# Token loads and row stores moved between the q and the k stores in the projection

**Profiler page.** The page is one execution under the profiler, slowest core; times in us unless marked ns, Lnnn a source line. Parts: engine busy times, 40 slices in busy tenths (PEclk is TensorE's granted clock), DMA queues, the critical chain, the costliest instruction groups (busy, mean ns, idle before and its releaser), DMA issues. The chain is left out here.

```text
span 1073.2 us, 27693 instructions
## 1 busy us (share of the span) xinstructions
PE 959.5 (89%) x7688; PEld 912.7 (85%) x7688; DVE 846.3 (79%) x2206; ACT 769.1 (72%) x2031; POOL 427.8 (40%) x633
## 2 busy tenths in 40 slices
PE   4876798999999999999984999999999999999995
PEld 3765687989898989998984999989999999899995
DVE  5655499877888888888863898888888888888885
ACT  4553487888989898989862766666667767667673
POOL 4000012424242424242443455555555555556555
PEclk9997899999999999999996999999999999999998
DMA  3766722181818182727323312222212223221210
GB/s 126 251 234 208 228 79 61 46 190 32 192 53 191 52 186 56 179 80 156 95 88 124 69 31 34 42 36 42 29 26 41 44 42 46 39 31 36 35 21 20
DMA packets 73892, 95.78 MB, mean 89 GB/s; under 512 B 15357, under 2 KB 48768, under 8 KB 73728
## 3 DMA queue, kind: packets, MB, share of 16 engines
q1 hardware_dynamic: 56640, 77.96, 26.5%
q0 software_dynamic: 17216, 17.40, 10.2%
HBM read 63.44 MB, written 35.53 MB: 92 GB/s over the span
## 5 line engine op out<-in xcount | busy, mean ns | idle before, releaser
L903 ACT ACTIVATE weights_qkv<-weights_qkv,low 128x256 f32<-128x256 f32 (+1 forms) x512 | 242.2, 478 | 33.6 <-DVE low L713 33.3
L1282 ACT ACTIVATE hid<-ps_experts,b_s 128x256 f32<-128x256 f32 x312 | 131.1, 473 | 143.1 <-PE ps_experts L1347 131.2
L1000 PE MATMUL ps_attend<-pt,v_m 128*128 128x192 f32 (+1 forms) x1536 | 203.2, 282 | 2.0 <-DVE pt L724 0.2
L724 DVE TENSOR_TENSOR pt<-ps_attend,pt 128x512 fp32r<-128x512 f32 (+1 forms) x256 | 158.8, 621 | 51.2 <-ACT pt L916 51.1
L1000 PEld LDWEIGHTS ps_attend<-pt,v_m 128*128 128x128 f32 x1536 | 188.4, 191 | 4.0 <-issue 4.0
L667 POOL MEMSET v_m<- 128x128 f32 x128 | 27.2, 212 | 374.7 <-PE ps_attend L1000 260.2
L1362 PE MATMUL ps_experts<-w_hi,h_hi 128*128 128x256 f32 x624 | 176.4, 283 | 0.0
L1347 PE MATMUL ps_experts<-xgt_hi,w_hi 128*128 128x256 f32 x624 | 174.1, 279 | 1.7 <-DVE xgt_lo L1212 1.7
L1347 PE MATMUL ps_experts<-xgt_hi,w_lo 128*128 128x256 f32 x624 | 173.8, 279 | 0.0
L1347 PE MATMUL ps_experts<-xgt_lo,w_hi 128*128 128x256 f32 x624 | 173.8, 278 | 0.0
L1362 PE MATMUL ps_experts<-w_hi,h_lo 128*128 128x256 f32 x624 | 173.1, 277 | 0.0
(11 more groups left out here) (163 smaller groups left out, 2146.9 us busy)
## 6 DMA issues: line engine op xcount, KB each, us to landing
weights_qkv<-in_w SPq DMA_DIRECT2D x15, 1024.0 KB, 7.6
weights_qkv<-in_x SPq DMA_DIRECT2D x16, 512.0 KB, 4.2
qk_hi<-weights_qkv SPq DMA_DIRECT2D x16, 512.0 KB, 3.7
qk_lo<-weights_qkv SPq DMA_DIRECT2D x16, 512.0 KB, 4.5
q_st<-qk_hi SPq DMA_DIRECT2D x128, 64.0 KB, 2.9
k_st<-qk_hi SPq DMA_DIRECT2D x128, 64.0 KB, 2.9
xn_rows<-weights_qkv SPq DMA_DIRECT2D x8, 512.0 KB, 5.8
k_st<-qk_lo SPq DMA_DIRECT2D x64, 64.0 KB, 2.9
```

Source lines behind the costliest of these rows:

```text
L724: v.tensor_tensor(lo[:, f:l], ps[:, bank_t[h], 0:l - f], hi[:, f:l].bitcast(F32), ALU.subtract).then_inc(s_plo, 1)
L903: ins = act.activation(wt[:, ring, at_tile(i)], wt[:, ring, at_tile(i)], ACT.Exp, bias=low[:, ring, i:i + 1], scale=-1.0, accum_out=total[ ...
L1000: ins = pe.matmul(ps[:, bank_o, o:o + z - a], v_m[:, ring, vv, t, :], w[:, a:z], start=(j == 0 and t == 0 and p == 0), stop=(j == HC - 1 a ...
L1282: ins = act.activation(hid[:, n % 2, j], ps[:, bank_h[n], j * ROWS:(j + 1) * ROWS], ACT.Relu, bias=b1[:, ds(e * FC + 2 * n + j, 1)])
```

**Timings so far.**

| | before |
|---|---|
| median of 3 runs | 1067.14 us (1064.76 to 1067.25) |
| profiled execution, its own time | 1074.94 us |
| its span in the trace | 1073.2 us |
| TensorE (PE) busy | 959.5 us (89%) |
| VectorE (DVE) busy | 846.3 us (79%) |
| ScalarE (ACT) busy | 769.1 us (72%) |
| GpSimd (POOL) busy | 427.8 us (40%) |
| DMA queue of SP | 77.96 MB, 26.5% of the 16 DMA engines' span |

**Computes.**

```python
xn = _layernorm(x, axis=-1)
x = x + attention(xn, Wqkv, bqkv, Wout, bout) + experts(xn, router_w, ..., top_k=2)
# the start of the attention, which is the stage that the change touches:
qkv = xn @ Wqkv + bqkv
q, k, v = jnp.split(qkv, 3, axis=-1)
```

**Change tried.** SP no longer begins a batch by loading the tokens of b+2 and storing the rows of b. The load of batch 2 and the row store of batch 0 go ahead of the loop. Within batch b, after the q stores and before the k stores, SP waits until batch b+1 is normalised, loads the tokens of b+3 into the x buffer that this freed, and stores the rows of b+1. The two further waits (the load of b+2 has landed, the row store of b has landed) stand there too. No other engine's program is changed, and the same bytes are moved by the same number of transfers.

```diff
--- before.py
+++ after.py
@@ -186,18 +186,17 @@
 
                 sp.wait_ge(s_x, 16 + START)
                 load(1, 1)
-                def batch(b, par):
-                    if more(b, 2):
-                        sp.wait_ge(s_x, 16 * b + 32 + START)
-                        sp.sem_inc(g.tick, 1)
-                    sp.wait_ge(s_xn, b + 1 + START)
-                    sp.sem_inc(g.tick, 1)
-                    if more(b, 2):
-                        load(b + 2, par)
-                    sp.wait_ge(s_xnout, 16 * b + START)
-                    sp.sem_inc(g.tick, 1)
+
+                def store_xn(b, par):
                     sp.dma_start(xn_rows[ds(b, 1)].rearrange("b p t d -> (b p) t d"),
                                  xn[:, par]).then_inc(s_xnout, 16)
+
+                sp.wait_ge(s_xn, 1 + START)
+                sp.wait_ge(s_x, 32 + START)
+                load(2, 0)
+                store_xn(0, 0)
+
+                def batch(b, par):
                     for half in range(2):
                         m = slice(half * DC, (half + 1) * DC)
                         sp.wait_ge(s_qklo, 4 * b + DC * half + DC + QK0)
@@ -205,6 +204,16 @@
                         for split, of in ((g.hi_dram, qk_hi), (g.lo_dram, qk_lo)):
                             sp.dma_start(split[ds(b, 1), m].rearrange("b m p n -> (b p) m n"),
                                          of[:, par, m]).then_inc(s_qkstore[par], 16)
+                        if half == 0 and more(b, 1):
+                            sp.wait_ge(s_xn, b + 2 + START)
+                            sp.sem_inc(g.tick, 1)
+                            if more(b, 3):
+                                sp.wait_ge(s_x, 16 * b + 48 + START)
+                                sp.sem_inc(g.tick, 1)
+                                load(b + 3, 1 - par)
+                            sp.wait_ge(s_xnout, 16 * b + 16 + START)
+                            sp.sem_inc(g.tick, 1)
+                            store_xn(b + 1, 1 - par)
 
                 with sp.Fori(0, B // 2 - 2) as pair:
                     for par in range(2):
```

**Effect.** Faster: a run takes 1.6% less time than it did.

The changed kernel takes 1051.17 us (median of 4 runs, 1047.06 to 1056.04) against 1066.22 us for the kernel before in the same comparison (4 runs). The ratio is 0.9839 with a 95% interval of 0.9806 to 0.9872: between 14 and 21 us faster.

What follows compares the result with a forecast made beforehand. No engine was full in the projection; late token loads held up VectorE, then TensorE. Taking 16 of TensorE's 18.2 us of waiting away, plus 1 us for the clock, left about 1050 us, range 1042 to 1060.

Steps and rivals of the forecast that it cites:

- The chain it named: Projection: VectorE's statistics of b+2 wait for the token load, 24.0 us, ahead of b+1's low part; TensorE then waits 18.2 us.
- The size of the wait: Projection: of TensorE's 18.2 us of waiting for the low part of the tokens, 16 us were to go.
- The clock: TensorE's clock, 0.78 from 84 to 102 us, should fall less often with fewer pauses; 1 us allowed.
- the forecast of 17 us: Whole gain: 16 us of TensorE's waiting in the projection plus 1 us for the clock, leaving about 1050 us.
- One mechanism: Token loads of the projection: taken out from behind 1 MB of k stores, every load from batch 3 gains about 5.5 us.
- a load leaves 5.5 us earlier: Batch 3's load, issued at 31.56 us though its buffer is free at 25.63, would go some 5.5 us earlier.
- The floors: Per projection batch: VectorE about 9 us, 3 MB of transfers 9.2 us at 342 GB/s; both close under the new period.
- the 10 to 11 that were forecast: Projection: new period of a batch, 10 to 11 us, close above the VectorE and transfer floors.
- The case against: Projection: transfers stay at 242 GB/s, 13 us a batch, ScalarE waits for q and k buffers; 1068 us; within 0.3% given 0.06.

**Why the prediction was right.**

The kernel became faster because SP, which issues every transfer, no longer issues a batch's token load last, behind the two stores of k (1 MB) and whatever follows them; so VectorE, and TensorE behind it, no longer wait for tokens after the first batch (batches count from 0). The prediction was 1050 us, between 1042 and 1060; measured were 1051.17 us (ratio 0.9839, 0.9806 to 0.9872). With the load alone at its new place the kernel took 1052.38 us (0.9825), with the row store alone 1067.21 us (0.9978, 0.9955 to 1.0001), beside 1068.45 us for the kernel before.

**The chain it named is the one that broke.** TensorE multiplies each batch's tokens as a high and a low part, and VectorE makes the low part. The prediction said that VectorE's statistics, which the normalisation needs, wait for the load of their batch, that in VectorE's order they stand ahead of the low part of the batch before, and that TensorE waits for that. After the change the statistics of batches 3 to 7 don't wait for tokens (19.2 us before), and TensorE waits nowhere in these batches for the low part (15.1 us before). Where only the row store was moved and the load stayed behind the k stores, both waits stayed (19.3 and 14.7 us).

**The size of the wait was taken a little too large.** It took 16 of TensorE's 18.2 us to go. Of these, 3.1 us belong to the first batch, ahead of any store; the change couldn't touch them. 15.1 us went. Another wait took some of it back: TensorE's wait for ScalarE's normalised rows rose from 3.3 to 5.8 us after the first batch's.

**The clock was worth 6 us, not 1.** The prediction allowed 1 us for a clock that falls less often with fewer pauses. Before the change TensorE's three longest pauses inside the projection, 2.85, 5.03 and 5.22 us, were each followed by matmuls at half the clock. The stretch behind the second pause (length, PE busy, PEclk, DMA share, GB/s; kernel before) shows it:

```profile
84.00:88.30 4.30, 4.30 (x11) 0.50 0.72 260
```

The timeline of the same stretch and a little beyond (start, length):

```profile
84.45 0.63 PE L442 MATMUL ps_project<-xt_lo,w_hi 128*128 128x512 f32 x1
84.88 0.63 PE L442 MATMUL ps_project<-xt_hi,w_lo 128*128 128x512 f32 x1
...
88.61 0.40 PE L442 MATMUL ps_project<-xt_hi,w_lo 128*128 128x512 f32 x1
...
89.59 0.39 PE L442 MATMUL ps_project<-xt_hi,w_hi 128*128 128x512 f32 x1
89.82 0.40 PE L442 MATMUL ps_project<-xt_lo,w_hi 128*128 128x512 f32 x1
```

A granted clock of 0.50 is the lower of the two levels, 1.2 of 2.4 GHz; the matmuls start 0.43 us apart there and 0.23 us at the full level. From 83.87 to 88.61 us are 11 of them, 4.7 us instead of 2.6: 2.2 us lost. The third pause cost 2.1 us and the first 1.6 us in the same way, about 6 us in all. After the change the granted clock is 1.00 from 30 to 102 us. The Trainium skill, "TensorE: Matmul & The Clock Gate", Part 1, gives these two states of the clock; the granted clocks of 0.50 and 1.00 in this trace agree.

So the sum by the rows is 15.1 + 6 - 2.5 = 18.6 us. TensorE's last matmul of the projection in fact starts 20.0 us earlier (101.22 against 121.24 us), 1.4 us more than the sum, which stays open; 1.5 us are given back behind it, and the attention's first load comes 18.5 us earlier. That the sum and the 18.5 us agree to 0.1 us is thus partly luck. So is the forecast of 17 us: the waits were taken 3.4 us too large and the clock 5 us too small, and the two errors nearly cancelled.

**One mechanism was really two.** The prediction took the load out from behind the 1 MB of k stores, worked that out for batch 3, and let every later load gain about as much. For the two longest waits, those for the loads of batches 6 and 7, the k stores were not what stood ahead. Ahead of the load of batch 6 none of them was still moving: SP had just waited until all had landed (the k stores issued at 68.66 and 69.13 us, the table store after the wait at 72.91, the load at 73.86). The load of batch 7 came behind 12 gathers, the first issued at 85.28 us and the load at 92.23; the k stores ahead of these had landed by 89.0 us. When only these two loads were moved ahead of the wait and the gathers, the kernel took 1060.82 us (0.9936, 0.9899 to 0.9972), and the projection ended 8.3 of the 18.5 us earlier.

For the loads of batches 3 to 5 the k stores are the cause, though not by the same amount. The load of batch 3, issued at 30.81 us ahead of them, landed after 3.8 us and its statistics ran with no wait; issued at 31.56 us behind them, it landed after 7.1 us. In batches 4 and 5 the load took 5.0 and 5.4 us behind them and 3.8 and 3.7 us ahead of them. So the k stores held it for 3.3, 1.2 and 1.7 us; besides, SP issued it only 1.4 to 1.7 us after the first of them. 1 MB at the 342 GB/s that the trace shows for the end of the projection would be 3.07 us (an estimate), which fits batch 3 alone; why the three differ stays open. The Trainium skill, "DMA: Bandwidth & Descriptors", section "Queues, rings and completion order", states that each DMA engine takes the descriptors of a ring in order, and that all that SP issues goes to the same row of rings. The trace agrees: in these three batches the load landed 2.0 to 3.7 us after the second k store, which was issued ahead of it.

**That a load leaves 5.5 us earlier was not needed.** The prediction counted on loads that leave about that much earlier, as batch 3's does (25.96 against 31.56 us). When SP held the load back until the low part of k was ready, but still issued it ahead of the k stores, its statistics waited 0.3 us in five batches, and the kernel took 1055.68 us (0.9874, 0.983 to 0.9918). The remaining 3 us at the end of the projection (112.08 against 109.02 us) stay open: the intervals of the times overlap, and that run began its first transposes 0.7 us later.

**The floors held.** The prediction saw no more to be had because VectorE needs about 9 us a batch and a batch's 3 MB take 9.2 us at 342 GB/s (its estimate). The new period of 10.4 to 11.0 us a batch is within the 10 to 11 that were forecast, and the transfers ran denser, 310 GB/s from 54 to 66 us where the kernel before had 252. The case against, that they would stay at 13 us a batch and ScalarE would wait for the q and k buffers instead, didn't come: ScalarE's only wait for a transfer that the trace shows in the later batches is one of 0.7 us, for a row store. A little is given back at the end. SP issues its last k store 20.0 us earlier (102.05 against 122.07 us), but the attention's first load only 18.5 us earlier, since more stores are then still on their way: that last store takes 6.2 us to land where it took 4.6.

**What to carry to other kernels.**

Where one engine issues all transfers in order, a load's time is set by all that stands ahead of it there: the bytes of stores, but also waits and issues that have nothing to do with it. Look up in that engine's timeline what precedes each late load, one by one, since a list of waits adds up different causes under one name: here k stores, a wait for landed stores and 12 gathers. And price a wait on TensorE with the slow matmuls that follow it: here 15.1 us of waiting cost 6 us more.

**What the runs showed of the hardware that was not expected.**

- After each of the three pauses of 2.85, 5.03 and 5.22 us TensorE ran on at the lower level of its clock (granted 0.50 from 84.00 to 88.30 us, behind the second) for some 4 us, which lost 1.6 to 2.2 us a time: the clock added two fifths to the 15.1 us of waiting.
- The granted clock alone can mislead at the start of a trace: from 17 to 23 us the kernel before has a row of 1.00, while its matmuls of 512 columns start 0.43 us apart, as they do later at 0.50. The kernel after does the same, so the comparison is not touched.
- Loads and stores mixed in SP's one order reached 330 GB/s at a DMA share of 0.94 from 30 to 42 us after the change; the kernel before had 264 GB/s at 0.81 in the same window. The busy stretches did not become faster, the gaps went: the kernel before moved 371 GB/s from 36 to 38 us and next to nothing from 42 to 44 us (1 GB/s) and from 55 to 57 us.
